# One phase, reordered: where the feed-forward steps stand among the attention tiles

## The chip, the cores and the metric

The kernel runs on one core of a Trainium2 chip. Its time is the device time of one launch in microseconds (us); the runs shown are whole launches, and the profile is one further launch with the hardware profiler on. TensorE does the matrix products, VectorE (DVE) the elementwise work and reductions, ScalarE (ACT) the activations and copies, GpSimd (POOL) more elementwise work, and SyncE (SP) issues the DMAs. Each engine runs its own instructions in order and waits for the others by semaphores.

## The reference

Eight sequences of 1024 tokens and 256 features go through four sublayers, each as `x = x + layernorm(f(layernorm(x)))`, all in float32:

- an attention in which the 16 heads of one token attend to each other (16 x 16 scores for each token, a softmax, and a sum over the heads' values), with an output projection;
- a mixture of 16 experts with a shared one;
- a Mamba block of two directions (a scan over 256 tokens at a time), joined, normalised and weighted;
- "BitLinear", which is what the change is about: `h = x @ Wf` to 1024 hidden features, `r = max(h, 0)`, and `r*r @ Wp` back to 256.

The sequences are independent of each other.

## The kernel before

After a stretch that prepares the weights, and the attention of the first sequence, a loop over the eight sequences runs one phase each: experts, then Mamba, then a **merged part** in which the BitLinear of this sequence is interleaved by hand with the attention of the next one. So there are seven merged parts with both, and after the eighth Mamba a last one with BitLinear alone (`then` is false, and the attention calls are skipped). All four compute engines have the order of this part written out, as a loop `for i in range(NT)` over the eight attention tiles (128 tokens each).

**Attention of tile i.** `transposed`, `project_qk` and `project_v` (TensorE, lines 601 to 620) make the tile's queries, keys and values, two tiles ahead. `products(i)` on DVE (line 722) multiplies queries by keys; POOL's `pre_add(i)` (line 799) adds part of these; `scores(i)` on TensorE (line 631, 24 matmuls) sums the rest: this is what the change's description calls the score sum. DVE's `maxima(i)` (lines 733 and 738) takes the maximum off, ACT's `exps(i)` (line 693) exponentiates, POOL's `probs(i)` (line 542) multiplies by the values, and DVE's `outputs(i)` (lines 754 to 768) sums and scales. SP stores each tile's result to a scratch in DRAM (`store_heads`) and, when all eight are there, loads them back in another layout (`load_heads`, line 578). Then `heads()` on TensorE transposes them (line 641) and projects them (line 657), and DVE's `out_proj` (line 774) evacuates that and starts the closing layer norms (`dve_close`). Tile 7's `probs` is split between POOL and DVE.

**BitLinear.** The 1024 tokens are two halves, in the order second chunk, first chunk. A half has eight **up steps** (`up(s)` on TensorE, line 1690, four matmuls each in the trace; `relu(s)` and `square` on ACT, lines 1924 and 1933) and four **down tiles** (`bit_down(n)`, line 1704, 16 matmuls each; ACT's `bit_out(n)`, line 1937, evacuates one). Steps 0 to 7 are the first half's, 8 to 15 the second's; down tiles 0 to 3 and 4 to 7 likewise. A half's down tiles wait for all its squares, and the two halves share the buffer `r2`, so the second half's up steps come after the first half's down tiles. Ahead of step 8 TensorE transposes the second half's normalised input (`xn_tensor`, line 483, at tile `XN_AT`), and ACT copies it (line 492).

After the down tiles each half is closed: `f_close` (DVE: statistics, and for the second half the application, line 449), `ln_rstd` (POOL), for the first half `norm_bias` (POOL) and `norm_close(fcs, ...)` (ACT, line 1815, four instructions), then `add_residual` (POOL, line 473) and `x_store` (SP, line 1188). Mamba's own closing, another `norm_close(mcs, ...)`, stands at tiles 1 and 4 (`NORM_LAST`), on ACT behind that tile's `bit_out`.

**The order.** The tables `UP_AT`, `DOWN_AT` and `XN_AT` say in which tile a step stands. In a tile TensorE does `scores(i)`, `transposed(i + 2)`, the transposes of `XN_AT`, the up steps, the down tiles, `project_qk(i + 2)` and `project_v(i + 2)`. ACT does `x_evac(i + 2)`, `xn_scalar`, `exps(i)`, `spread_v(i + 1)`, the `relu`s, the `bit_out`s, `spread_q(i + 2)`, and the `norm_close`s. DVE does `products(i + 1)`, `maxima(i)`, `outputs(i - 1)` and then what closes a layer norm. POOL does `pre_add(i + 1)`, `probs(i)`, and then the same. SP's order behind the attention's stores is `x_store(0)`, `load_heads()`, `x_store(1)`, and the loads of the next experts' weights.

Behind tile 7 the engines finish with

```python
f_close(1, "stats")
f_close(1, "apply")
if then:
    dve.wait_ge(f_added, NT)
    dve_close()
```

on DVE, where `f_added` counts the residual's tiles that POOL has added, and with `heads()` and `pe_close()` on TensorE.

Of the kernel before, what the change touches and what calls it, by code (L numbers as in the profile page):

```python
# [41 lines left out]
NF = HF // P  # L42
# [31 lines left out]
def build(nc, a, out):  # L74
    ctx = ExitStack()
    with ctx:
        def sb(name, shape, dt=F32):
            return ctx.enter_context(nc.sbuf_tensor(name, shape, dt))
# [6 lines left out]
        ytok = sb("ytok", [P, NT, C])  # L85
# [46 lines left out]
        def bank(i, n=1):  # L132
            return ps[:, i * CH:(i + n) * CH]
# [341 lines left out]
        def xn_tensor(pe, s, c, nth, banks, src=ytok):  # L475


            applied, added, xn_t = s[4:7]
            for i in range(CT):
                if nth is not None:  # L480
                    pe.wait_ge(applied, nth * CT + i + 1)
                for k in range(KC):
                    mm = nc.tensor.transpose(bank(banks[k])[:, i * P:(i + 1) * P],
                                             src[:, c * CT + i, k * P:(k + 1) * P], ident[:])
            mm.then_inc(xn_t, 1)
# [423 lines left out]
        for seq in range(NSEQ):  # L909
# [85 lines left out]
            FSTEPS = [(c, j) for c in (1, 0) for j in range(NF)]  # L995
            FTILES = [c * CT + t for c in (1, 0) for t in range(CT)]
            NB0 = 2
            UP_AT = {0: (2, 3), 1: (4, 5), 2: (6, 7), 5: (8, 9, 10), 6: (11, 12, 13), 7: (14, 15)}
            DOWN_AT = {3: (0, 1), 4: (2, 3), 7: (4, 5, 6, 7)}
            XN_AT = 5  # L1000
            CLOSE_LAST = {3: "stats2"}
            CLOSE_LAST_POOL = {0: "rstd1", 1: "add", 3: "rstd2"}
            NORM_LAST = {1: 1, 4: 2}
# [7 lines left out]
            with Phase(nc, " ".join((EXPERTS, closing("e_"), MAMBA, closing("m_"), BITLINEAR, closing("f_"), ATTENTION))) as (block, sems):  # L1011
# [6 lines left out]
                fcs = [sems.pop(0) for _ in range(NCLOSE)]  # L1018
# [190 lines left out]
                def _(dve):  # L1209
# [193 lines left out]
                    def close_step(c, name, nth, naff):  # L1403

                        what, level = name[:-1], int(name[-1])
                        if what == "stats":
                            if level == 2:
                                dve.wait_ge(m_added, CT * (naff + 1))
                            ln_stats(dve, mcs, xt if level == 2 else ytok, c, nth + level)
                        elif level == 0:  # L1410
                            ln_affine(dve, mcs, c, nth, naff)
                        else:
                            ln_apply(dve, mcs, xt if level == 2 else ytok, c, nth + level)
# [38 lines left out]
                    def f_close(n, what):  # L1452

                        c = 1 - n
                        if what == "stats":
                            ln_stats(dve, fcs, ytok, c, n, f_ev, n * CT)
                        else:
                            ln_apply(dve, fcs, ytok, c, n)
# [12 lines left out]
                    for i in range(1, NT):  # L1471
                        if then:
                            if i + 1 < NT:
                                products(i + 1)
                            maxima(i)
                            outputs(i - 1)
                        if i in CLOSE_LAST:
                            close_step(0, CLOSE_LAST[i], 3, 1)
                        if i == 5:
                            f_close(0, "stats")  # L1480
                    if then:
                        outputs(NT - 1)
# [7 lines left out]
                def _(pe):  # L1490
# [187 lines left out]
                    def up(s):  # L1678

                        c, j = FSTEPS[s]  # L1680
                        if s == 0:
                            pe.wait_ge(wf_in, 16)
                            pe.wait_ge(scanned, DS * NU)
                            pe.wait_ge(xn_ev, len(XN_PE))
                        if s == NF:
                            pe.wait_ge(m_xn_ready, KC)
                        if s >= 2:
                            pe.wait_ge(relu_done, s - 1)
                        for k in range(KC):
                            mm = nc.tensor.matmul(bank(4 + s % 2), WfT[:, k, j * P:(j + 1) * P],  # L1690
                                                  xnT[:, k, c * CH:(c + 1) * CH], start=(k == 0), stop=(k == KC - 1))
                        mm.then_inc(h_mm, 1)

                    def bit_down(n):

                        i = FTILES[n]
                        pe.wait_ge(sq_done, NF * (n // CT + 1))
                        if n == 0:
                            pe.wait_ge(out_ev, NU)
                            pe.wait_ge(wp_in, 16)  # L1700
                        if n >= 2:
                            pe.wait_ge(f_ev, n - 1)
                        for j in range(NF):
                            mm = nc.tensor.matmul(f_slot(n), r2[:, j, i % CT * P:(i % CT + 1) * P], WpT[:, j, :], start=(j == 0), stop=(j == NF - 1))  # L1704
                        mm.then_inc(f_mm, 1)
# [38 lines left out]
                    for i in range(NT):  # L1744
                        if then:
# [3 lines left out]
                            if i + 2 < NT:  # L1749
                                transposed(i + 2)  # L1750
                        if i == XN_AT:
                            pe.wait_ge(relu_done, NF)
                            pe.wait_ge(f_ev, CT)
                            xn_tensor(pe, mcs, 0, 5, (4, 5))
                        for s in UP_AT.get(i, ()):
                            up(s)
                        for n in DOWN_AT.get(i, ()):
                            bit_down(n)
# [8 lines left out]
                def _(act):  # L1767
# [42 lines left out]
                    def norm_close(cs, src, c, k):  # L1810

                        act.wait_ge(nb_made, 2 * (k + 1 - NB0))
                        for i in range(CT):
                            t = c * CT + i
                            nc.scalar.activation(ytok[:, t, :], src[:, t, :], ACT.Identity, bias=nbias[k][:, i:i + 1],  # L1815
                                                 scale=rstd[:, t:t + 1]).then_inc(cs[4], 1)
# [97 lines left out]
                    def rectified(s):  # L1914
                        c, j = FSTEPS[s]
                        return r2[:, j, :]

                    def relu(s):
                        act.wait_ge(h_mm, s + 1)
                        if s == 0:  # L1920
                            act.wait_ge(du_done, NU)
                        if s == NF:
                            act.wait_ge(f_mm, CT)
                        nc.scalar.activation(rectified(s), bank(4 + s % 2), ACT.Relu).then_inc(relu_done, 1)  # L1924
                        if s % NF:
                            square(s - 1)
                        if s % NF == NF - 1:
                            square(s)
# [20 lines left out]
                    for i in range(NT):  # L1949
                        if then:  # L1950
                            if i + 2 < NT:
                                x_evac(i + 2)
                        if i == XN_AT:
                            xn_scalar(act, mcs, 0, 0, (4, 5))
                        if then:
                            exps(i)
                            if i + 1 < NT:
                                spread_v(i + 1)
                        for s in UP_AT.get(i, ()):
                            relu(s)  # L1960
                        for n in DOWN_AT.get(i, ()):
                            bit_out(n)
                        if then and i + 2 < NT:
                            spread_q(i + 2)
                        if i in NORM_LAST:
                            norm_close(mcs, ytok if NORM_LAST[i] == 1 else xt, 0, 2 + NORM_LAST[i] - 1)
                        if i == 6:
                            norm_close(fcs, ytok, 1, 4)
                    if then:
                        act_close()  # L1970

# [1 line left out]
                def _(pool):  # L1973
# [134 lines left out]
                    for i in range(NT):  # L2108
                        if then:
                            if i + 1 < NT:  # L2110
                                pre_add(i + 1)
                            probs(i)
                        if i in CLOSE_LAST_POOL:
                            close_step(0, CLOSE_LAST_POOL[i], 3, 1)
                            if CLOSE_LAST_POOL[i] != "add":
                                level = int(CLOSE_LAST_POOL[i][-1])
                                norm_bias(mcs, 0, 3 + level, 2 + level - 1)
                        if i == 5:
                            ln_rstd(pool, fcs, 1, 0)
                            norm_bias(fcs, 1, 0, 4)  # L2120
                        if i == 6:
                            add_residual(pool, fcs, 1, 0)
                    ln_rstd(pool, fcs, 0, 1)
                    add_residual(pool, fcs, 0, 1)
# [53 lines left out]
```

## Time and profile before

| | us |
|---|---|
| median of 3 runs (lowest to highest) | 6634.8 (6627.84 to 6636.96) |
| the profiled execution, its own time | 6625.42 |
| its span, first to last instruction | 6623.6 |
| TensorE busy in the span | 5575.1 (84%) |
| DVE busy | 5277.5 (80%) |
| POOL busy | 4311.5 (65%) |
| ACT busy | 3180.0 (48%) |

The mean clock granted to TensorE was 0.943 of full speed. The busy shares are means over stages with different limits, so they don't say what a change in one stage is worth; for that the stage itself has to be looked at. The eight sequences take much the same time each. The example below is the fourth merged part: it runs from Mamba's last scan, which ends 3299.74 us after the span's start, to the last down tile, which ends at 3443.89; the next sequence's experts begin at 3471.08.

### The profile page before, as it was taken

The numbers are of one execution on the slowest core, as the hardware profiler recorded it, in microseconds if no ns is written. First come the engines' busy times: TensorE is split into PE (matmuls) and PEld (weight loads), VectorE is DVE, ScalarE is ACT, GpSimd is POOL, SyncE is SP. The second block draws the span as 40 slices with busy tenths as digits, with TensorE's granted clock in tenths as the row PEclk, the third lists the DMA queues.
The fourth block names the chain that finished last, engine by engine and source line by source line (L and its number), as shares of the span: only waits on it lengthen the run. The fifth ranks groups of instructions, "written<-read, shape, count | busy, mean of one in ns | idle before, by whom it ended". The sixth has DMA issues, their size and how long they took to land. (4 is left out here: it accounts for less than half of the span.)

```text
span 6623.6 us, 57737 instructions
## 1 busy us (share of the span) xinstructions
PE 5575.1 (84%) x17964; PEld 3176.4 (48%) x17964; DVE 5277.5 (80%) x5936; ACT 3180.0 (48%) x6694; POOL 4311.5 (65%) x2638
## 2 busy tenths in 40 slices
PE   5788898787988879888789887898878888888887
PEld 3444455443644436444365444554445544454444
DVE  5579975799758997499974999659987599865995
ACT  1156631576316762166522675227742377424673
POOL 3269861699617886188761996629965399644984
PEclk8899999999999999999999999999999999999998
DMA  2101111111111111011120111101111011110110
GB/s 79 46 33 48 39 36 51 36 49 48 25 49 42 46 52 45 29 42 46 51 56 13 45 49 51 55 10 49 46 49 54 14 52 45 43 47 20 49 49 29
DMA packets 252055, 284.57 MB, mean 43 GB/s; under 512 B 144954, under 2 KB 209378, under 8 KB 245860
## 3 DMA queue, kind: packets, MB, share of 16 engines
q1 hardware_dynamic: 251748, 280.88, 13.2%
q8 instruction: 143, 2.34, 0.1%
q14 instruction: 164, 1.34, 0.1%
HBM read 259.76 MB, written 21.07 MB: 42 GB/s over the span
## 5 line engine op out<-in xcount | busy, mean ns | idle before, releaser
L2082 POOL TENSOR_TENSOR wk<-wk 128x1024 f32<-128x1024 f32 x1024 | 2381.4, 2360 | 23.0 <-DVE wk L1383 14.2
L1373 DVE TENSOR_TENSOR_SCAN wk<-ps,wk 128x1024 f32<-128x1024 f32 x1024 | 2315.6, 2281 | 91.4 <-ACT ps L1910 58.8
L1594 PE MATMUL ps<-wk,ident 128*128 128x512 f32 x4096 | 2029.5, 623 | 24.1 <-DVE wk L1393 24.1
L1910 ACT ACTIVATE ps<-wk,Aneg 128x255 f32<-128x255 f32 x4096 | 1702.0, 462 | 702.3 <-DVE wk L1373 690.9
L1594 PEld LDWEIGHTS ps<-wk,ident 128*128 128x128 f32 x4096 | 750.6, 200 | 653.4 <-issue 612.7
L1383 DVE TENSOR_TENSOR wk<-wk,ps 128x1024 f32<-128x1024 f32 x800 | 959.7, 1200 | 11.0 <-issue 10.9
L438 POOL TENSOR_SCALAR rstd<-mv 128x4 f32<-128x4 f32 x128 | 30.6, 239 | 1056.6 <-DVE mv L430 1055.5
L1589 PE MATMUL ps<-wk,sel 112*128 112x256 bf16 x800 | 230.6, 288 | 497.1 <-DVE wk L1383 488.9
L1537 PE MATMUL ps<-xnp,inT 128*128 128x256 f32 (+1 forms) x2048 | 559.6, 399 | 85.1 <-ACT wk L1780 62.7
L542 POOL TENSOR_TENSOR wk<-wk 128x4096 f32<-128x4096 f32 x64 | 530.7, 8294 | 59.9 <-ACT wk L693 59.9
L1537 PEld LDWEIGHTS ps<-xnp,inT 128*128 128x128 f32 x2048 | 395.5, 198 | 329.9 <-issue 117.2
L2010 POOL TENSOR_TENSOR wk<-wk 128x1024 f32<-128x1024 f32 x224 | 521.0, 2360 | 3.2
L1228 DVE TENSOR_TENSOR wk<-wk,ps 128x512 f32<-128x512 f32 x192 | 131.8, 687 | 435.0 <-PE ps L1640 434.2
L1589 PEld LDWEIGHTS ps<-wk,sel 112*128 112x128 bf16 x800 | 77.9, 97 | 821.8 <-DVE wk L1383 780.7
L1356 DVE SCALAR_TENSOR_TENSOR wk<-ps,convw,wk 128x256 f32<-128x256 f32 x768 | 369.5, 483 | 62.5 <-ACT wk L1822 43.0
L1634 PE MATMUL ps<-xnp,wk 128*128 128x512 f32 x768 | 395.4, 639 | 21.1 <-PEq L71 21.1
L1640 PE MATMUL ps<-xnp,wk 128*128 128x512 f32 x768 | 374.5, 610 | 0.0
L1878 ACT ACTIVATE wk<-ps 128x512 f32<-128x512 f32 x192 | 114.6, 597 | 522.8 <-PE ps L1634 522.8
L631 PE MATMUL ps<-wk,ident 128*128 128x256 f32 x1536 | 357.4, 390 | 4.4 <-DVE wk L738 3.3
L1500 PE MATMUL ps<-wk 128*128 128x256 f32 x1536 | 346.1, 382 | 0.0
L799 POOL TENSOR_TENSOR wk<-wk 128x1024 f32<-128x1024 f32 x64 | 152.2, 2379 | 294.2 <-DVE wk L722 294.2
L722 DVE TENSOR_TENSOR wk<-wk,ps 128x4096 f32<-128x4096 f32 x64 | 282.5, 4415 | 70.5 <-ACT wk L680 70.5
(192 smaller groups left out, 7361.9 us busy)
## 6 DMA issues: line engine op xcount, KB each, us to landing
wk<-bc_scr SPq DMA_DIRECT2D x312, 512.0 KB, 3.6
wk<-in_wgT SPq DMA_DIRECT2D x8, 1536.0 KB, 7.7
wk<-in_wuT SPq DMA_DIRECT2D x8, 1536.0 KB, 10.8
wk<-in_wdn SPq DMA_DIRECT2D x8, 1536.0 KB, 6.9
wk<-in_x SPq DMA_DIRECT2D x16, 512.0 KB, 8.1
wk<-in_x SPq DMA_DIRECT2D x8, 1024.0 KB, 5.7
o_scr<-wk SPq DMA_DIRECT2D x64, 128.0 KB, 3.0
wk<-o_scr SPq DMA_DIRECT2D x32, 256.0 KB, 3.5
```

The source lines that it names most:

```text
L542: return engine.tensor_tensor(prodO[i % 2][:, heads], Es[i % 2][:, heads].rearrange("p q (a k) -> p q a k", a=1).broadcast_to([P, n, D, H] ...
L631: mm = nc.tensor.matmul(s_slot(), ident[:], prodS[i % 2][:, d, :], start=(d == order[0]), stop=(d == order[-1]))
L1356: V.scalar_tensor_tensor(out=o, in0=x[:, s:s + MC], scalar=convw[:, d, e, TAPS - 1 - j:TAPS - j], in1=o, op0=ALU.mult, op1=ALU.add)\
L1373: V.tensor_tensor_scan(h, in_time(d, flat(decay(m))), h, 0.0, ALU.mult, ALU.add).then_inc(scanned, 1)
L1383: V.tensor_tensor(hc[w % RC], hb[m % DS], col(c_row()).broadcast_to([P, NDI, MC]), ALU.mult)\
L1537: mm = nc.tensor.matmul(o, inT[:, d, k, row:row + P], xnp[:, k, x0:x0 + (XW if kind == X else MC)], start=(k == 0), stop=(k == KC - 1))
L1594: mm = nc.tensor.matmul(bank(j), ident[:], h[:, 2 * j:2 * j + 2, :] .rearrange("p e t -> p (e t)"), start=first, stop=last)
L1634: mm = nc.tensor.matmul(bank(s % 2), wgT[:, k, j * P:(j + 1) * P], xnT[:, k, c * CH:(c + 1) * CH], start=(k == 0), stop=(k == KC - 1))
L1640: mm = nc.tensor.matmul(bank(2 + s % 2), wuT[:, k, j * P:(j + 1) * P], xnT[:, k, c * CH:(c + 1) * CH], start=(k == 0), stop=(k == KC - 1))
L1910: nc.scalar.activation(decay(m)[:, e, rest(d)], dl[g % 2][:, e, rest(d)], ACT.Exp, scale=Aneg[:, d, e, n:n + 1]).then_inc(dA_done, 1)
L2010: nc.gpsimd.tensor_tensor(hb[n], hb[n], col(Bb[j % 2][:, i, :]).broadcast_to([P, NDI, MC]), ALU.mult).then_inc(pw, 1)
L2082: nc.gpsimd.tensor_tensor(hb[n], du[g % 2], col(Bb[j % 2][:, n % NB, :]) .broadcast_to([P, NDI, MC]), ALU.mult).then_inc(dbu, 1)
```

## The change

Only the order of the merged part changes; every instruction stays.

- Up steps 8 to 15 stood in tiles 5, 6 and 7 (three, three and two); now all eight stand in tile 7, behind the last score sum. The transposes ahead of them (`XN_AT`) move from tile 5 to tile 7 with them.
- Down tiles 0 to 3 stood two each in tiles 3 and 4; now one each in tiles 3, 4, 5 and 6. Down tiles 4 to 7 stay in tile 7.
- The closing of the first half (DVE's statistics and POOL's `ln_rstd` and `norm_bias` at tile 5, ACT's `norm_close(fcs, ...)` and POOL's `add_residual` at tile 6) moves to tile 7. On ACT it now stands behind the tile's `relu`s and ahead of its `bit_out`s; on POOL and DVE behind `probs(7)` and `outputs(6)`.

```diff
-            UP_AT = {0: (2, 3), 1: (4, 5), 2: (6, 7), 5: (8, 9, 10), 6: (11, 12, 13), 7: (14, 15)}
-            DOWN_AT = {3: (0, 1), 4: (2, 3), 7: (4, 5, 6, 7)}
-            XN_AT = 5
+            UP_AT = {0: (2, 3), 1: (4, 5), 2: (6, 7), 7: tuple(range(NF, 2 * NF))}
+            DOWN_AT = {3: (0,), 4: (1,), 5: (2,), 6: (3,), 7: (4, 5, 6, 7)}
+            XN_AT = 7
...
-                        if i == 5:
+                        if i == 7:
                             f_close(0, "stats")
...
                             relu(s)
+                        if i == 7:
+                            norm_close(fcs, ytok, 1, 4)
                         for n in DOWN_AT.get(i, ()):
                             bit_out(n)
...
-                        if i == 6:
-                            norm_close(fcs, ytok, 1, 4)
...
-                        if i == 5:
+                        if i == 7:
                             ln_rstd(pool, fcs, 1, 0)
                             norm_bias(fcs, 1, 0, 4)
-                        if i == 6:
                             add_residual(pool, fcs, 1, 0)
```

## Rows read from the trace of the kernel before

**Rows 1.** Stretches of tiles 2, 3: length, busy PE, PEld, DVE, ACT, POOL; clock, DMA.

```profile
3348.55:3360.89 12.34, 12.34 (x45) 7.78 (x44) 10.43 (x8) 5.37 (x12) 12.34 (x7) 1.00 0.11 13
3360.89:3376.70 15.81, 15.81 (x69) 12.35 (x68) 12.23 (x16) 2.29 (x6) 15.81 (x3) 1.00 0.16 17
```

**Rows 2.** Timeline of TensorE, tiles 3 to 7 (start, length, line; idle before).

```profile
3366.39 7.07 PE L1704 MATMUL ps<-wk 128*128 128x256 f32 x32
...
3398.01 1.04 PE L483 MATMUL ps<-ident,ytok 128*128 128x128 f32 x8
3400.22 5.42 PE L1690 MATMUL ps<-xnp,wk 128*128 128x512 f32 x12 [1.16 <-ACT xnp L492]
...
3414.15 5.32 PE L1690 MATMUL ps<-xnp,wk 128*128 128x512 f32 x12
3419.31 5.34 PE L631 MATMUL ps<-wk,ident 128*128 128x256 f32 x24
3424.49 3.60 PE L1690 MATMUL ps<-xnp,wk 128*128 128x512 f32 x8
3429.81 14.08 PE L1704 MATMUL ps<-wk 128*128 128x256 f32 x64 [1.72 <-ACT wk L1933]
```

**Rows 3.** Timeline of POOL: probs of tile 3, pre_add of tile 5.

```profile
3371.06 8.87 POOL L542 TENSOR_TENSOR wk<-wk 128x4096 f32<-128x4096 f32 x1
...
3381.94 2.35 POOL L799 TENSOR_TENSOR wk<-wk 128x1024 f32<-128x1024 f32 x1
```

**Rows 4.** Timeline of TensorE, the head transposes and projections behind the down tiles.

```profile
3445.50 1.10 PE L641 MATMUL ps<-ident,wk 128*128 128x128 f32 x6 [1.61 <-DMA wk<-o_scr]
3446.43 1.07 PE L657 MATMUL ps<-wk 128*128 128x256 f32 x4
...
3447.56 1.03 PE L657 MATMUL ps<-wk 128*128 128x256 f32 x4
...
3450.64 1.10 PE L657 MATMUL ps<-wk 128*128 128x256 f32 x4 [1.84 <-DVE ytok L774]
```

**Rows 5.** Timeline of DVE: tile 7's result; the first out_proj.

```profile
3439.07 0.42 DVE L768 TENSOR_TENSOR wk<-wk,ps 128x256 f32<-128x256 f32 x1
...
3450.07 0.76 DVE L774 TENSOR_TENSOR ytok<-ps,bo 128x256 f32<-128x256 f32 x2 [1.29 <-POOL xt L473]
```

**Rows 6.** What line 774 waited for, whole span (releaser: us, times).

```profile
  POOL xt L473: 9.1, 7
```

**Rows 7.** Timeline of SP: the loads of the heads.

```profile
3442.55 1.92 SPq L578 DMA_DIRECT2D wk<-o_scr  x4
```

**Rows 8.** Timeline of TensorE, first attention and third merged part: idle, then slow.

```profile
180.59 8.45 PE L631 MATMUL ps<-wk,ident 128*128 128x256 f32 x24 [3.26 <-DVE wk L738]
...
2636.63 1.23 PE L641 MATMUL ps<-ident,wk 128*128 128x128 f32 x6 [1.67 <-DMA wk<-o_scr]
2637.66 1.92 PE L657 MATMUL ps<-wk 128*128 128x256 f32 x4
...
2639.80 1.59 PE L657 MATMUL ps<-wk 128*128 128x256 f32 x4
```

**Rows 9.** Busy times by engine and granted clock behind two idle times.

```profile
2637.50:2641.00 3.50, 3.50 (x11) 2.83 (x11) 2.20 (x4) 0.97 (x3) 2.90 (x5) 0.51 0.29 99
...
6562.80:6566.30 3.50, 3.50 (x9) 2.79 (x10) 0.43 (x5) 0.00 (x0) 1.71 (x4) 0.51 0.00 0
```

**Rows 10.** Timeline of TensorE and ACT, the last merged part, BitLinear alone.

```profile
6562.70 15.77 PE L1704 MATMUL ps<-wk 128*128 128x256 f32 x64 [4.10 <-ACT wk L1933]
6579.52 1.82 PE L483 MATMUL ps<-ident,ytok 128*128 128x128 f32 x8 [1.05 <-ACT ytok L1815]
6582.51 14.01 PE L1690 MATMUL ps<-xnp,wk 128*128 128x512 f32 x32 [1.17 <-ACT xnp L492]
6598.76 14.08 PE L1704 MATMUL ps<-wk 128*128 128x256 f32 x64 [2.25 <-ACT wk L1933]
...
6578.78 2.07 ACT L1815 ACTIVATE ytok<-xt,wk,rstd 128x256 f32<-128x256 f32 x4
```

## The prediction, made before the changed kernel was run

> **What bounds the kernel now.** I read the merged part of one sequence, the fourth, since only there the order changes; the seven that hold both jobs are alike. The busy time of each engine by stretches comes first. In tile 2 and tile 3 TensorE is busy for the whole stretch (12.34 of 12.34 us, 15.81 of 15.81), DVE for 10.43 and 12.23 [rows 1]. POOL reads as full too, but with work that is not the tile's own: a tile needs one `probs` and one `pre_add` from it, 8.87 + 2.35 = 11.2 us [rows 3]. So TensorE sets the pace of the tiles.
>
> TensorE's own timeline says the same of the rest: from tile 3 to the last down tile it sits idle twice only, 1.16 us for the copy behind the transposes of `XN_AT` and 1.72 us for the last squares ahead of down tile 4 [rows 2]. The last down tile ends at 3429.81 + 14.08 = 3443.9.
>
> Behind it the question is what the next stage waits for. The heads start on TensorE after 1.61 us idle, on a DMA, and TensorE stops again for 1.84 us, on DVE's first `out_proj` [rows 4]. That one waits for POOL's residual of the second half [rows 5], and so it was in all seven merged parts: 9.1 us in 7 waits [rows 6]. Down tile 7, its evacuation, statistics, `rstd`, application and residual are thus the path, 6.18 us from 3443.89 to 3450.07, and the heads lie beside it.
>
> **Tiles 3 to 6.** Two up steps (tile 2) or one down tile take TensorE the same: 3.60 us for two steps, 14.08 / 4 = 3.52 for a down tile [rows 2]. So a tile with one down tile has tile 2's length, 12.34 us, and tile 3's 15.81 is that plus 3.47 for its second one. From the end of `scores(3)` at 3366.3, three tiles of 12.34 bring `scores(6)` to 3403.4; down tile 3 (3.5) and `scores(7)` (5.34) end at 3412.2. Before, the last score sum ended at 3419.31 + 5.34 = 3424.65, so it comes 12.4 us earlier. That is what was taken out ahead of it: steps 8 to 13 (5.42 + 5.32 us) and the transposes with their wait (1.04 + 1.16), less the overlaps of neighbouring rows. It is moved, not saved.
>
> Does another engine become the bound at this pace? POOL runs without a gap from `probs(3)`: `pre_add(5)` ends at 3381.94 + 2.35 = 3384.3 as before, then `probs(4)`, `pre_add(6)`, `probs(5)`, `pre_add(7)` end at 3393.2, 3395.5, 3404.4 and 3406.7. `scores(7)` starts at 3406.9 and needs `pre_add(7)` only for its last third, so some 3.5 us are to spare. DVE's own work of a tile is 10.43 us [rows 1]; `products(7)`, behind `outputs(4)`, which waits for `probs(4)` at 3393.2 and takes 5 us, ends at about 3402.7, 4 us early. I cost this part at zero; the bounds are zero and, if POOL's margin were gone, 1 us for each us that it is late. No gain: TensorE has no idle time in these tiles that could be saved.
>
> **Tile 7.** Behind 3412.2 TensorE has the transposes (1.04), the wait for the copy (1.16, the same two ACT instructions), eight up steps, the wait for the squares (1.72) and four down tiles (14.08). In the last merged part 32 such matmuls in a row took 14.01 [rows 10]. The sum is 3412.2 + 1.04 + 1.16 + 14.01 + 1.72 + 14.08 = 3444.2, less 0.16 us of overlap at two seams: 3443.9, as before. The order on TensorE is new and the work and its two waits are the same.
>
> The first half's closing is moved past more: DVE does its statistics behind `outputs(6)`, at about 3422.4, POOL its `rstd` at 3424, ACT its four `norm_close` instructions (2.07, as in [rows 10]) behind the last square at 3429.8 and so to 3431.9, ahead of down tile 4's end at 3433.3. Nothing waits there. POOL's residual then ends at about 3433.3, and SP's queue is what hangs on it: `x_store(0)` waits for that residual and `load_heads` is queued behind it. The four loads take 1.92 us to issue [rows 7] and on the page 3.5 us to land, so the heads are there at about 3439, 5 us ahead of TensorE. Tile 7's own result, at 3439.49 before [rows 5], comes some 8 us earlier and no longer decides.
>
> So the heads start as soon as the last down tile ends, 1.61 us earlier. This buys nothing: `out_proj` still waits for the residual at 3450.04. TensorE does the same 3.3 us of heads from 3443.9 and then waits, in one piece, for what it waited for in two, 1.61 + 1.84 = 3.45 us.
>
> **What that one idle time does to the clock.** Idle times of 1.61 and 1.84 us left the projections at 1.07 and 1.10 us [rows 4]. One of 1.67 in the third merged part brought the clock to 0.51 of full speed, that is to 1.2 GHz [rows 9]: the two projections behind it took 3.73 us from first start to last end, against 2.16 in the fourth part (2639.80 + 1.59 - 2637.66 [rows 8], and 3447.56 + 1.03 - 3446.43 [rows 4]). That was free, since these ran beside the residual's path. After 3.26 us idle 24 matmuls took 8.45 against 5.34, 3.1 more [rows 8, 2]; after 4.10 us the clock was 0.51 and four down tiles took 15.77 against 14.08, 1.7 more [rows 9, 10]. After 2.25 us nothing was lost [rows 10]. With 3.45 us, projections 2 and 3 should run slow, and now they are on the path: DVE's evacuation of projection 3 opens the statistics that lead to the phase's end. Bounds: 0 and 3.1 us in each of seven parts. I take 1.57, from the same instructions, and in six of the seven, since 1.61 and 1.67 us idle went both ways: 9.4 us lost. A gain is excluded, as nothing gets ahead of the residual.
>
> The Trainium skill (TensorE: Matmul & The Clock Gate, HAM oscillation — how this bites in real kernels) says that a burst of matmuls starts at half rate again after a long enough idle gap, and by the gap length it gives this one lies on the very edge and may leave the clock up; the sum would then be the last merged part's alone. The rows have slow bursts after shorter gaps, and I go by them.
>
> **The last merged part** has no attention, and two things get shorter there. The transposes waited for the second `norm_close(mcs, ...)`, which on ACT stood behind down tile 3's evacuation: 1.05 us idle and then 1.82 instead of 1.04 [rows 10]. It now stands in tile 4, behind down tile 1's, with its inputs ready; the transposes need only down tile 3's evacuation, 0.45 us after its end. They end at 6578.47 + 0.45 + 1.04 = 6579.96 instead of 6581.34: 1.4 saved. And ACT's first-half `norm_close` no longer stands between the last `relu`s: the idle time ahead of down tile 4 goes from 2.25 [rows 10] to the 1.72 of [rows 2]: 0.5 saved. Together 1.9 us; bounds 0 and 2.2.
>
> **The sum.** 0 for the tiles, 0 for tile 7, +9.4 for the clock, -1.9 for the last part: +7.5 us on the profiled execution's 6625.4, so 6632.9. The median of the runs lies 9.4 us higher, at 6634.8; the same difference makes it 6642.3. A change under 0.2%, about 13 us, is what a measurement of this kernel can't tell from none.
>
> **The rivals.**
> 1. *The clock holds.* TensorE's idle time in one piece does no more harm than 2.25 us did [rows 10]. Then only the last part's 1.9 us are left: 6632.9. Against it are the slow bursts after 3.26 and 4.10 us.
> 2. *The clock costs its ceiling.* The slow stretch covers most of projections 2 to 7, and each merged part loses the 3.1 us of [rows 8]: 7 x 3.1 - 1.9 = +19.8, 6654.6. It decides from (13 + 1.9) / 7 = 2.1 us a part on. For it: all six projections and the head transposes between them are on the path by then. Against: the two other slow bursts lost 1.57 and 1.7.
> 3. *The earlier heads are worth their wait.* If something in the closing does hang on the heads, 7 x 1.61 = 11.3 us and the last part's 1.9 are won: 6621.6. Against it, [rows 6] has the residual as the releaser in all seven.
> 4. *The change doesn't do what it says*: POOL or DVE holds the score sums back by more than its margin, or SP's loads come late behind `x_store(0)`. Each us beyond 3.5 (POOL) or 5 (loads) costs up to 7 us in all. The sums above leave no place for it; two us would bring 6656.
>
> **Chances.** The forecast 0.52, the clock holds 0.22, its ceiling 0.11, the heads are worth something 0.09, late POOL or loads 0.06. The forecast and the first rival lie within 13 us of before. Of the forecast's chance I give 0.05 to slower, for a price near 2 us a part; the ceiling and the late engines add 0.17 to it. The third rival lies on the boundary, so half of it goes to faster, and 0.04 more for what I don't see. That makes faster 0.08, same 0.70, slower 0.22. The range goes from 6625 (the last part's gain and the runs' lower end, 7 below the median) to 6655 (the ceiling).
>
> **What the changed profile would show.** The last `maxima` some 12.4 us before where it was, measured from Mamba's last scan; the last down tile at the same place, 144.15 us behind it (3443.89 - 3299.74), within 0.3. No idle time ahead of line 641; 3.4 to 3.5 us ahead of the third projection of line 657, `out_proj` still released by POOL's line 473, and a granted clock of 0.5 over projections 2 and 3, which then take 1.6 to 1.9 us each. In the last part 1.7 us instead of 2.25 ahead of the last 64 matmuls. I am wrong if the last down tile moves by more than 1 us against the last scan, if line 774 is released by line 657 first, or if the clock stays at 1.00 there.

## The result, and the profile after

The changed kernel took 6659.59 us (median of 5 runs, 6646.96 to 6662.01) against 6628.91 (5 runs, 6627.84 to 6636.96): a ratio of 1.004 with a 95% interval of 1.0027 to 1.0053. It is slower by 30.7 us, more than the 13 us below which the prediction counted a change as none, and 4.6 us above the range that was given. The forecast of 6642.3 was +7.5 us on a median before of 6634.8 (3 runs); with 5 runs that median is 6628.91, so the change itself was missed by 23 us. The profiled execution of the changed kernel is one of its five runs, and the fastest; in it the change shows 6645.2 - 6623.6 = 21.5 us, and the rows below account for those.

The page of the changed kernel: span, busy times, granted clock in 40 slices.

```profile
span 6645.2 us, 57737 instructions
...
PE 5606.6 (84%) x17964; PEld 3199.8 (48%) x17964; DVE 5271.5 (79%) x5936; ACT 3179.9 (48%) x6694; POOL 4326.5 (65%) x2638
...
PEclk8899999999989999999999999999999999999998
```

The instructions are the same, yet TensorE is busy for 31.5 us more (5575.1 before), at a mean granted clock of 0.937 instead of 0.943. That is a first sign that its matmuls were slower, not that it waited longer.

TensorE's timeline in the fourth merged part of the changed kernel (start, length, line, operation; in brackets the idle time before and who ended it). Mamba's last scan ends here at 3306.23, so 6.49 us are to be taken off to compare with the kernel before.

```profile
3413.20 5.34 PE L631 MATMUL ps<-wk,ident 128*128 128x256 f32 x24
3418.38 1.04 PE L483 MATMUL ps<-ident,ytok 128*128 128x128 f32 x8
3420.58 14.01 PE L1690 MATMUL ps<-xnp,wk 128*128 128x512 f32 x32 [1.17 <-ACT xnp L492]
3436.31 14.08 PE L1704 MATMUL ps<-wk 128*128 128x256 f32 x64 [1.72 <-ACT wk L1933]
3450.23 0.82 PE L641 MATMUL ps<-ident,wk 128*128 128x128 f32 x6
3451.13 1.13 PE L657 MATMUL ps<-wk 128*128 128x256 f32 x4
...
3457.14 2.05 PE L657 MATMUL ps<-wk 128*128 128x256 f32 x4 [3.58 <-DVE ytok L774]
...
3459.41 1.92 PE L657 MATMUL ps<-wk 128*128 128x256 f32 x4
...
3461.54 1.67 PE L657 MATMUL ps<-wk 128*128 128x256 f32 x4
...
3479.80 1.19 PE L1634 MATMUL ps<-xnp,wk 128*128 128x512 f32 x1 [2.67 <-PEq L71]
```

Against [rows 2]: the last score sum starts at 3406.71 on the old scale, 12.6 us earlier; behind it stands what was moved, with the same two waits; the last down tile ends at 3450.39, 144.16 us behind the last scan, where it was. Against [rows 4]: the heads start without a gap, and the two idle times of 1.61 and 1.84 us have become one of 3.58. Behind it the third and the fourth projection take 2.05 and 1.92 us. Before, the third took 1.10 [rows 4], and the fourth 1.03:

```profile
3451.80 1.03 PE L657 MATMUL ps<-wk 128*128 128x256 f32 x4
```

The next experts begin 29.41 us behind the last down tile, 2.2 later than before (27.19).

What DVE's line 774 waited for, whole span of the changed kernel (releaser: us, times):

```profile
  PE ps L657: 48.0, 38
  POOL xt L473: 9.1, 7
```

POOL's residual still ends the same seven waits [rows 6]: the earlier heads bought nothing. Waits for the projections went from 33.2 us in 34 to 48.0 in 38.

The same view by stretches in the changed kernel (length; busy PE, PEld, DVE, ACT, POOL; granted clock): behind the idle time, in the next experts, and where the next Mamba begins.

```profile
3456.00:3462.80 6.80, 5.66 (x15) 4.51 (x16) 2.62 (x8) 0.74 (x2) 0.54 (x1) 0.50 0.79 269
...
3490.10:3497.00 6.90, 6.90 (x15) 3.80 (x16) 4.06 (x26) 2.16 (x3) 0.00 (x0) 0.51 0.00 0
3497.00:3499.72 2.72, 2.72 (x7) 1.18 (x7) 1.67 (x10) 0.08 (x1) 0.00 (x0) 1.00 0.00 0
3606.23:3613.03 6.80, 5.15 (x15) 3.29 (x13) 1.84 (x5) 2.18 (x4) 0.00 (x0) 0.50 0.01 2
```

And of the kernel before, in the experts and at the same distance (300.0 us) from the last scan:

```profile
3484.00:3487.50 3.50, 3.50 (x6) 1.44 (x5) 3.26 (x19) 1.78 (x2) 0.00 (x0) 0.51 0.00 0
3487.50:3491.00 3.50, 3.50 (x9) 1.55 (x9) 2.72 (x21) 0.45 (x1) 0.00 (x0) 1.00 0.00 0
3599.74:3606.54 6.80, 5.17 (x23) 3.88 (x22) 4.92 (x11) 2.25 (x4) 0.00 (x0) 1.00 0.00 0
```

So the loss does not stop at the heads. In the experts the second stretch at 0.51, that is at 1.2 GHz, is twice as long, and Mamba's first matmuls, at 2.4 GHz before, now run at 1.2. TensorE's timeline there, the first eight of line 1537, before:

```profile
3599.19 2.01 PE L1537 MATMUL ps<-xnp,inT 128*128 128x259 f32 x8 [1.16 <-ACT xnp L492]
```

And in the changed kernel:

```profile
3608.64 3.82 PE L1537 MATMUL ps<-xnp,inT 128*128 128x259 f32 x8 [1.17 <-ACT xnp L492]
```

A sequence can be cut at four marks of the timeline: Mamba's last scan, the end of the last down tile, the next experts' first matmul, Mamba's first scan. The seven sequences that hold a merged part, in us:

| | merged part | to the experts | experts to first scan | Mamba's scans | sum |
|---|---|---|---|---|---|
| before, each | 144.15 | 27.2 (once 27.57) | 171.4 (once 171.1) | 466.2 | 808.8 to 809.1 |
| after, 1st | 145.84 | 28.80 | 171.17 | 466.17 | 811.99 |
| 2nd | 144.15 | 29.70 | 175.05 | 463.67 | 812.56 |
| 3rd | 144.16 | 29.52 | 175.04 | 463.66 | 812.38 |
| 4th | 144.17 | 29.41 | 173.37 | 469.07 | 816.01 |
| 5th | 145.77 | 28.77 | 171.20 | 466.04 | 811.78 |
| 6th | 144.16 | 29.60 | 173.46 | 469.12 | 816.34 |
| 7th | 145.79 | 28.75 | 171.21 | 462.89 | 808.65 |
| change, all seven | +5.0 | +13.8 | +11.1 | -2.9 | +27.0 |

With 3.6 us less ahead of the first merged part, where both kernels do the same, and 1.9 less behind the last Mamba, that is the 21.5. The changed kernel's first part has to be read with care: tile 0 of the first merged part stands ahead of everything that the change moves, so its 1.7 us goes with those 3.6 us and is no effect of the new order.

The merged part itself grew in three of seven, in tile 0. There the idle time is the same in both kernels; only the slow stretch behind it became longer. TensorE's timeline, changed kernel, first merged part:

```profile
903.02 2.08 PE L619 MATMUL ps<-wk 128*128 128x256 f32 x4 [1.90 <-ACT wk L687]
...
905.35 7.56 PE L631 MATMUL ps<-wk,ident 128*128 128x256 f32 x24
```

Kernel before, fourth merged part:

```profile
3333.35 1.65 PE L619 MATMUL ps<-wk 128*128 128x256 f32 x4 [1.89 <-ACT wk L687]
...
3335.25 6.41 PE L631 MATMUL ps<-wk,ident 128*128 128x256 f32 x24
```

And the last merged part of the changed kernel, which has no attention:

```profile
6602.33 1.07 PE L483 MATMUL ps<-ident,ytok 128*128 128x128 f32 x8 [0.51 <-issue]
6604.56 14.01 PE L1690 MATMUL ps<-xnp,wk 128*128 128x512 f32 x32 [1.16 <-ACT xnp L492]
6620.29 14.08 PE L1704 MATMUL ps<-wk 128*128 128x256 f32 x64 [1.72 <-ACT wk L1933]
```

0.51 us instead of 1.05 ahead of the transposes, 1.07 instead of 1.82 for them, and 1.72 instead of 2.25 ahead of the last down tiles [rows 10].

### The profile page after: what moved, and what is told of

Read it like the earlier page. It is cut to its first block and busy times, and to the rows that moved or that the text cites. A ratio compares the mean times of both kernels' runs of the same rounds, so it can differ in the third digit from the quotient of the medians.

```text
span 6645.2 us, 57737 instructions
## 1 busy us (share of the span) xinstructions
PE 5606.6 (84%) x17964; PEld 3199.8 (48%) x17964; DVE 5271.5 (79%) x5936; ACT 3179.9 (48%) x6694; POOL 4326.5 (65%) x2638
## 5 line engine op out<-in xcount | busy, mean ns | idle before, releaser
L438 POOL TENSOR_SCALAR rstd<-mv 128x4 f32<-128x4 f32 x128 | 44.5, 347 | 1074.3 <-DVE mv L430 1073.7
L1822 ACT ACTIVATE wk<-ps,convb,convw 128x256 f32<-128x256 f32 x224 | 126.5, 565 | 442.3 <-PE ps L1537 442.3
```

## The experiments

Theory A: the one idle time lowers the clock, and that is the whole loss. Rival B: the new order is slower by itself. Rival C: it is the sum of the idle time that lowers the clock, not its being in one piece. Theory D, added to A: a delay at the merged part's end moves the later slow stretches and so costs a multiple of itself. The fillers are matmuls of `ident` with `woT` into a free bank, whose result nothing reads; each shows as two records.

**e1: work in the idle time.** The changed kernel, with six fillers between the second and the third projection.

```diff
+                def filler(n):
+                    for _ in range(n):
+                        nc.tensor.matmul(bank(6)[:, 0:C], ident[:], woT[:, 0, :], start=True, stop=True)
...
+                        if i == 2:
+                            filler(fill)
...
-                        heads()
+                        heads(fill=6)
```

> The changed kernel with six matmuls on constants, into a PSUM bank that nothing reads, put on TensorE behind the head transposes of tile 4, where the changed kernel leaves TensorE idle for 3.58 us in one piece. Theory A (that idle time brings the clock down; the projections behind it run slow on the path, and the later shift moves the other slow stretches too): the idle time shrinks to about 1 us, projections 2 and 3 take 1.03 to 1.10 us again, from the last down tile to the next experts 27.2 us as in the kernel before instead of 28.8 to 29.7, and the launch takes about 6627 us (6628.9 less the last part's 1.9). Rival B (the new order itself costs, in DVE's, POOL's or SP's queues, and the slow clock only goes with it): no gain from the filler, 6655 to 6662.

6629.91 us (11 runs), ratio to the kernel before 0.9998 [0.9989, 1.0007]. TensorE's timeline, fourth merged part:

```profile
3457.72 2.75 PE L647 MATMUL ps<-wk,ident 128*128 128x256 f32 x12
3461.39 1.13 PE L667 MATMUL ps<-wk 128*128 128x256 f32 x4 [0.91 <-DVE ytok L787]
```

By stretches, the fillers' and the one behind them:

```profile
3457.70:3461.30 3.60, 2.78 (x14) 2.12 (x12) 2.30 (x6) 0.37 (x1) 2.98 (x4) 1.00 0.01 2
3461.30:3464.70 3.40, 3.31 (x18) 2.85 (x19) 1.85 (x7) 0.74 (x2) 0.00 (x0) 1.00 0.91 252
```

0.91 us idle instead of 3.58, the clock stays at 1.00, the projection takes 1.13. The next experts start 27.15 us behind the last down tile, and from the second merged part on every sequence takes 808.8 to 809.0 again. Some 30 us come back for 2.75 us of useless work.

**e2: the same idle time, in two pieces.** No filler; TensorE waits ahead of the heads for POOL's second `rstd`, about as long as it had waited for its DMA before the change.

```diff
+                    if hold:
+                        pe.wait_ge(*hold)
...
-                        heads()
+                        heads(hold=(fcs[2], 3))
```

> The changed kernel, with the heads on TensorE held back until POOL has begun the second half's rstd, some 1.5 us behind the last down tile: the idle time is in two pieces again, about 1.5 and 1.9 us, as in the kernel before, the sum the same, and no other engine's order is touched. Theory A: the clock stays up, or falls where the heads lie beside the residual's path; 6625 to 6632 us. Rival B (the order costs): as the changed kernel, 6655 to 6662. Rival C (it is the sum of the idle time that counts, not its being in one piece): slow projections as in the changed kernel, 6650 or more.

6627.46 us (11 runs), 0.9995 [0.9986, 1.0004]. TensorE's timeline, fourth merged part:

```profile
3450.29 0.88 PE L641 MATMUL ps<-ident,wk 128*128 128x128 f32 x6 [1.51 <-POOL rstd L438]
...
3455.53 1.10 PE L667 MATMUL ps<-wk 128*128 128x256 f32 x4 [1.91 <-DVE ytok L787]
```

1.51 + 1.91 = 3.42 us idle in all, as much as before the change, and from the second merged part on nothing is lost: 27.2 to 27.6 us to the experts and 808.8 to 809.0 a sequence. In the first part the same two waits did lower the clock, and the experts start 28.78 us behind the last down tile, as in the changed kernel (sequence 811.95):

```profile
1027.46 1.62 PE L667 MATMUL ps<-wk 128*128 128x256 f32 x4 [1.91 <-DVE ytok L787]
...
1029.31 1.91 PE L667 MATMUL ps<-wk 128*128 128x256 f32 x4
```

A wait put in wins back what the change lost. B falls: with the new order kept, e1 and e2 are as fast as the kernel before, with the heads early or held back. C falls in six parts of seven; two pieces make the slow stretch rare here, not impossible.

**e3: the down tiles back in pairs.** The changed kernel with the old places of down tiles 0 to 3.

```diff
-            DOWN_AT = {3: (0,), 4: (1,), 5: (2,), 6: (3,), 7: (4, 5, 6, 7)}
+            DOWN_AT = {3: (0, 1), 4: (2, 3), 7: (4, 5, 6, 7)}
```

> The changed kernel with the first half's down tiles back in pairs in tiles 3 and 4; the second half's up steps stay behind the last score sum. Theory A: the last score sum comes as early, the heads are ready as early, and the idle time stays in one piece, so nothing is won: 6650 to 6664 us. Rival B1 (one down tile in each of tiles 3 to 6 costs): back to about 6629.

6670.18 us (5 runs), 1.006 [1.0046, 1.0074]: slower than the change, a miss of 6 us above what was expected. TensorE's timeline, fourth merged part:

```profile
3419.13 1.96 PE L611 MATMUL ps<-wk 128*128 128x512 f32 x4 [0.55 <-ACT wk L673]
...
3429.89 5.42 PE L631 MATMUL ps<-wk,ident 128*128 128x256 f32 x24 [1.84 <-DVE wk L738]
...
3473.91 2.04 PE L657 MATMUL ps<-wk 128*128 128x256 f32 x4 [3.58 <-DVE ytok L774]
```

The 3.58 us is there too, so it comes with the move of the up steps, not with the spread of the down tiles. Without a down tile, tiles 5 and 6 have too little for TensorE: it waits for ACT and DVE, and the merged part takes 147.0 to 148.7 us. Of the change's two halves, the spread is needed by the other one.

**e4: meant as a delay and nothing else.** The kernel before, with one reduction on DVE ahead of the last `ln_apply` of the closing.

```diff
+                    if late:
+                        nc.vector.reduce_sum(mx[:, 0, 0:8], prodS[1][:, 0:8, :], AX.X)
...
-                        dve_close()
+                        dve_close(True)
```

> The kernel before, with one more DVE instruction (a sum over 2048 elements, about 2.3 us) ahead of the last layer norm application of each merged part: the next experts start some 2 us later, while TensorE is idle and its clock is low anyway, and nothing else is changed. It asks why the changed kernel loses more than what the merged parts' ends show (about 14 us of 27). If a delay there only adds: 7 x 2.0 = 14 us, 6643. Theory D (a later start meets the clock's slow and fast stretches otherwise, in the experts and in Mamba): other than 14 by several us, 6648 to 6665, with the slow stretch of the experts 3.4 us longer or shorter and a merged part that starts with a longer slow stretch in some of the seven.

6645.67 us (11 runs), 1.0023 [1.0014, 1.0032]: +16.2 us, 2.3 for each of seven. DVE's timeline, fourth merged part:

```profile
3469.50 2.28 DVE L787 TENSOR_REDUCE mx<-wk 128x8 f32<-128x2048 f32 x1
3471.69 1.79 DVE L449 TENSOR_SCALAR ytok<-xt,mv,rstd 128x256 f32<-128x256 f32 x4
```

In the kernel before:

```profile
3464.74 2.93 DVE L449 TENSOR_SCALAR ytok<-xt,mv,rstd 128x256 f32<-128x256 f32 x4 [0.35 <-POOL rstd L440]
```

The reduction takes 2.28 us, but the 0.35 us wait goes and the four applications behind it come closer together (1.79 instead of 2.93), so the experts start only 0.82 us later (28.03 against 27.2, in six of the seven parts; 29.60 in the other), where 2 had been expected. Seven times 0.82 us, simply added, would be 5.7 us; the interval of the ratio gives 9 to 21. These 0.82 us cost 2.3: the experts take 173.5 us in five of seven, Mamba's scans 463.5 to 469.0, and the sequences 808.8 to 815.2. D stands: a delay here is not simply added.

**e8: the change in one part of seven.** The kernel before; only the fourth merged part has the new order.

```diff
+            NEW = seq == 3
+            if NEW:
+                UP_AT = {0: (2, 3), 1: (4, 5), 2: (6, 7), 7: tuple(range(NF, 2 * NF))}
+                DOWN_AT = {3: (0,), 4: (1,), 5: (2,), 6: (3,), 7: (4, 5, 6, 7)}
+                XN_AT, AT_STATS, AT_ADD = 7, 7, 7
+            else:
...
```

> The new order in the fourth merged part alone; the other seven sequences keep the old one. The stretch from its last down tile to the next experts should be 1.6 to 2.4 us longer than 27.2. If that delay only adds, the launch takes 6631 to 6632 us, and the sequences behind it take 809.0 us each as before. If a delay moves the later slow stretches of TensorE's clock until the sequences lie as before (theory D), the sequence from that part on takes other than 811, or one or two behind it differ from 809.0, and what is lost in all is a multiple of about 3.4 us, the step between the lengths of sequence seen so far (805.5, 809.0, 812.4, 815.8): 3.4 or 6.8.

6642.29 us (11 runs), 1.0015 [1.0006, 1.0024], 12 us above the kernel before (4 to 16 by the interval, where the delay alone would be 2.4). In the profiled execution (span 6633.0) the experts behind that part start 2.4 us late, its sequence takes 816.38, the next three 808.95, 811.81 and 808.96; the three ahead of it 808.84 to 809.09. TensorE's timeline, in the fourth merged part and in tile 0 of the fifth:

```profile
3449.72 2.05 PE L657 MATMUL ps<-wk 128*128 128x256 f32 x4 [3.58 <-DVE ytok L774]
...
4148.81 2.07 PE L619 MATMUL ps<-wk 128*128 128x256 f32 x4 [1.91 <-ACT wk L687]
...
4151.14 7.60 PE L631 MATMUL ps<-wk,ident 128*128 128x256 f32 x24
```

By stretches, in the experts and where Mamba begins:

```profile
3483.10:3489.90 6.80, 6.80 (x14) 3.68 (x14) 4.06 (x26) 2.16 (x3) 0.00 (x0) 0.50 0.00 0
...
3599.20:3606.00 6.80, 5.15 (x15) 3.38 (x14) 1.78 (x5) 2.20 (x4) 0.00 (x0) 0.50 0.01 2
```

One delay of 2.4 us makes the same slow stretches at the same places as in the changed kernel, and then, in a merged part whose order is the old one, tile 0's 7.60 instead of 6.41. It costs 816.38 - 808.97 = 7.4 us in its own sequence and 2.8 two sequences on, 10.2 in all. That is three of the steps of 3.4 us between the lengths of a sequence, where one or two had been expected.

**e5, e6, e7, e9, e10: can the slow stretches be filled?** If slow stretches cost so much, taking others away should gain. Fillers were put at the closing (17 ahead of the token transposes, 2 behind them), and 3 in tile 0, into the 1.9 us idle ahead of line 619:

```diff
-                def pe_close():
+                def pe_close(fill=0, behind=0):
+                    filler(fill)
...
+                    filler(behind)
...
+                            if i == 0:
+                                pe.wait_ge(out_ev, NU)
+                                filler(3)
```

e5 is e1 with those at the closing; e6 is the kernel before with them.

> The changed kernel with the six filler matmuls behind the head transposes, as in the run before, and 17 + 2 more around the last transposes of the merged part, where TensorE is idle for 8.23 us in both kernels while DVE and POOL close the layer norms. If the slow clock at the start of the experts costs what it seems to (5 to 6 us of matmuls at half speed, so about 3 us in each of seven parts), this ends some 20 us below the kernel before, 6603 to 6615. If the wait of 2.7 us at the phase's end brings the clock down anyway, it stays at 6625 to 6630.

> The kernel before with the 17 + 2 fillers around its last transposes alone. Same question without the change: 6605 to 6617 if the experts' slow start costs 3 us a part, 6627 to 6632 if not. Against the kernel with both fillers it says what the new order is worth once the clock is kept out of it: by the last part alone 1.9 us, which five rounds hardly resolve.

Both miss: 6634.11 (12 runs), 1.001 [0.9999, 1.0022], and 6640.52 (11 runs), 1.0022 [1.0009, 1.0036], where some 20 us of gain had been expected; e6 is 9.0 us slower than the kernel before. Two of e5's runs (6661 and 6667) and three of e6's (6663 to 6672) lie far above the others, and no trace shows why. The token transposes run at full clock, all but a last pair in e5, and so do the first experts in e6, but in e5 in two of the seven parts only. Where they do, the clock falls later, where the experts or Mamba need it: in e5 the sequences take 805.5 to 815.8, in e6 805.6 to 815.3.

e7 is e5 with the three in tile 0.

> As the kernel with both fillers, and three more filler matmuls in tile 0, ahead of project_v(2), where TensorE is idle for 1.9 us and scores(1) then runs slow (6.41 us instead of 5.45 in the kernel before). If that slow stretch is on the path it is worth another 1.6 us in each of seven parts, 11 us: 6592 to 6604. If DVE or POOL holds tile 0 anyway, nothing.

6624.01 us (11 runs), 0.9987 [0.9979, 0.9996]: the best kernel of all, 7.5 us (0.1%) ahead of the kernel before, but 20 us short of what was expected. TensorE's timeline, tile 0 of the fourth merged part:

```profile
3330.82 1.56 PE L647 MATMUL ps<-wk,ident 128*128 128x256 f32 x6
3332.79 1.13 PE L619 MATMUL ps<-wk 128*128 128x256 f32 x4 [0.41 <-ACT wk L700]
...
3334.06 5.45 PE L631 MATMUL ps<-wk,ident 128*128 128x256 f32 x24
```

Tile 0 runs at full clock and each merged part takes 142.57 us, 1.6 less. Yet from the third on each sequence takes 808.95 to 808.98, as in the kernel before; the experts take 173.3 instead of 171.4. The 1.6 us are saved and then given back.

e9 is e1 with the three in tile 0, e10 the kernel before with them.

> The changed kernel with fillers at the two places where an idle time of the merged part brings the clock down ahead of work on the path: six behind the head transposes, three in tile 0; none at the phase's end. The merged part should take 142.6 us instead of 144.15. If what is saved adds up, 7 x 1.6 and the last part's 1.9: 6629 less 13, 6616 us. If the later slow stretches take it back (theory D), sequences of 809.0 us again and 6624 to 6629.

> The kernel before with the three fillers in tile 0 alone. Merged part 142.6 instead of 144.15 us in each of seven. If savings add: 6629 less 11, 6618 us. If theory D holds, sequences of 809.0 again, 6627 to 6631; and between this and the changed kernel with two fillers, which differ by the new order and the filler behind the heads, the last part's 1.9 us.

6635.6 (11 runs), 1.0006 [0.9998, 1.0015], and 6629.3 (11 runs), 1.0001 [0.9991, 1.0011]. All their merged parts take 142.6 us too (142.56 to 142.68), and the sequences 805.2 to 812.5 in e9 and 806.1 to 812.5 in e10: no gain that can be measured. e10's time lies where theory D put it, though only one of its sequences takes 809.0; e9 lies 7 us above the range of either theory, though three of its sequences do. The 1.9 us that e9 should have had over e10, by the last part, are not seen.

## Why the prediction was wrong

**Right: tiles 3 to 7.** Costed at zero; the last score sum came 12.6 us earlier (12.4 predicted), and the last down tile ends where it was. In the four merged parts whose tile 0 did not change, the part takes 144.15 to 144.17 us. Nothing on POOL, DVE or SP came late: rival 4 is out.

**Right: no gain from the earlier heads.** The residual still decides, in seven of seven. Rival 3 is out, by the trace and by e2, which holds the heads back and is as fast as the kernel before.

**Right: the mechanism.** One idle time, 3.45 us predicted and 3.58 measured, lowers the clock to 0.50 over the third and fourth projections. Rival 1, that the clock holds, happened in no part. e1 and e2 show it from two sides: work in the gap, or the gap cut in two, brings back the whole loss. The Trainium skill (TensorE: Matmul & The Clock Gate, HAM oscillation — how this bites in real kernels) has a gap of this length on the edge, and would let one of 1.9 us pass. Here the first went slow in seven of seven, and tile 0 already goes slow behind 1.9 us. With that gap filled (e10) the slow stretch in tile 0 is gone.

**Wrong: the size of the clock's term.** "I take 1.57, from the same instructions, and in six of the seven [...]: 9.4 us lost." Measured at the experts' start, part by part, it was 13.8 in all seven. In three of them it was 1.5 to 1.6, as priced; in the other four 2.1 to 2.4, because there the slow stretch was 6.8 us long and covered the fifth projection as well (3456.00 to 3462.80 in the fourth part; 1.67 us at 3461.54). No part kept its clock. The bounds of 0 and 3.1 were right.

**Wrong: the sum.** "0 for the tiles, 0 for tile 7, +9.4 for the clock, -1.9 for the last part" takes a delay at the merged part's end as something that is added to the time, and leaves everything behind it as it was. This is the step that failed. Behind the late start lay another 11.1 us in the experts and 3.3 in tile 0 (the table's 5.0 without the first part's 1.7), less 2.9 in Mamba: 11.5 us in stretches that the change does not touch. These places are read from one execution. That a late start costs more than itself, the medians show: 2.3 us a part for 0.82 (e4, where the order is the old one), and 12 us, 10.2 in the profile, for 2.4 (e8, where one part has the new order). The trace had it: the kernel before has slow stretches in the experts, tile 0 and Mamba in every sequence, and they sat at fixed places in it (the granted clock is 0.50 from 160.5 to 177 us behind the last scan in all seven, and the seven sequences agree within 0.3 us). I priced one slow stretch and never asked what would become of the others.

The last part was right: -1.9 predicted and measured. Rival 2 came nearest in time (6654.6), but by another road: its ceiling at the heads was not reached (13.8 of 21.7 us), and the rest was lost elsewhere.

**Open.** Why just these sequence lengths recur, and which of them a delay leads to, is not settled: e8 was expected at 3.4 or 6.8 us and cost 10.2, e9 fell outside both of its ranges, and the kernels with fillers gained 7.5 us at most where some 20 had been expected. The first sequence can be long without any late start (815.40 in e1, 812.54 in e10). The profiled execution also lost less (21.5 us) than the median run (30.7), of which there is no trace.

## What to carry to other kernels

Idle time that is free on TensorE is free only while the clock holds: two waits of under 2 us cost nothing here, and the same time in one piece cost 30 us in 6630, so, before moving work in front of a wait, look at what idle times grow together. Where the trace shows slow stretches, a local saving or delay is not to be added up: measure it, since a delay of 0.8 us cost 2.3 and a saving of 1.6 was given back. A few useless matmuls, or a wait that cuts the gap, repair such a place. Useless matmuls at every idle place won 7.5 us at most (e7), and at the closing alone they lost 9 (e6).

## What the runs showed of the hardware

The length of a sequence returns to the same value: 808.92 to 808.98 us stands from the third sequence on in the kernel before, in e1, in e2 and in e7, whose merged parts are 1.6 us shorter; 812.4 and 805.5 were met in several kernels as well. I had expected a loop's time to follow the work in it.

A small instruction on POOL can take nine times its time. In the changed kernel the first half's `rstd` falls on DVE's product of line 542, in all seven merged parts; POOL's and DVE's rows (two timelines):

```profile
3428.63 2.17 POOL L438 TENSOR_SCALAR rstd<-mv 128x4 f32<-128x4 f32 x1 [2.43 <-DVE mv L430]
```

```profile
3428.46 2.25 DVE L542 TENSOR_TENSOR wk<-wk 128x2048 f32<-128x2048 f32 x1
```

The other 121 times this line takes 0.22 to 0.52 us. It starts 0.17 us behind DVE's instruction and ends 0.09 behind it; here nothing waited for it. It isn't any product on DVE that does this: inside the longer one of line 722, which takes one operand from a matmul's result (`ps`), it took 0.23 us all seven times that it lay wholly inside. I haven't tested what makes the difference.
